# Position attention on 64x64 array tiles: score tiles beside max units, single-bank exponentials, partial sums kept as pairs

## The edit

Scores and max units contract over 64 partitions only: even blocks of 512 keys lie in partitions 0 to 63 and odd ones in 64 to 127, and the queries are in both halves. Each score tile is followed by a max unit that lies in the other half of the rows (`x` in the new strings), units run six ahead of the scores across step borders. Weighing is split by row halves too, into both banks of `acc`. Scores use three single banks, and ScalarE's exponentials are of one tile each instead of two. Four of the eight groups of GpSimd (0, 1, 4, 5) keep their pairs, so that the sums have twelve slots. The projection of the attention's result adds a second matmul. The queries move to another buffer, and the next image is loaded in four parts.

```diff
+DUO_GROUPS = (0, 1, 4, 5)
+AHEAD1 = 6
-PE_STEP1 = ("u0 s0 u1 p u0 s1 u1 s2 u0 u1 s3 w0 u0 u1 S w1 u0 s4 T u1 s5 u0 w2 A u1 u0 w3 u2 s6 s7 u1 u0 u2 w4 w5 "
...
+PE_STEP1 = ("P1 x x p x x x w x w x x w x S x w A x x w T x x w x x w x x w x x w m x x w x x w x x w x x w x x w "
+             "r x x w")
+HELD = {'mix': 6, 'sum': 7, 'attn': 2, 'row': 5}
...
+            def query_tile(c, lt, kc):
+                h = C * (kc % 2)
+                return q1[h:h + C, c * CHUNK + lt * P:c * CHUNK + (lt + 1) * P]
...
+            def score_tile(b, c, t):
+                pe.wait_ge(exp_done, exp_no(b, 1, c, t))
+                h, tile = C * (t % 2), pair_tiles(t // 2)[t % 2]
+                own = tile % QT
+                halves(score_bank(c, t), key_block(tile // QT)[:, own * P:(own + 1) * P],
+                       q1[h:h + C, chunk(c)]).then_inc(scores_ready, 1)
...
                 for t in (2 * q, 2 * q + 1):
-                    h = C * (t % 2)
-                    w, bank = (gt[:, t, :], par) if layer == 0 else (pt_ct[:, t, 0:C], 0)
-                    last = mm(acc[h:h + C, bank, :], w, probs[:, t % 8, :], start=(q == 0),
-                              stop=(q == PAIRS[layer] - 1))
+                    o = C * (t % 2)
...
+                        for h in (0, 1):
+                            r = slice(C * h, C * h + C)
+                            last = mm(acc[o:o + C, h, :], pt_ct[r, pair_tiles(q)[t % 2], 0:C], probs[r, t % 8, :],
+                                      start=first, stop=final)
...
-                for g in range(GROUPS):
+                for g in range(SLOTS):
                     j = 32 * (g % 4)
-                    last = mm(acc[j:j + 32, 1, :], ones[:, :], quads[:, g, :], start=(g < 4), stop=(g >= 4))
+                    last = mm(sum_bank(c)[j:j + 32, :], ones[:, :], slots(c, g)[:, 0, :], start=(g < 4), stop=(g >= SLOTS - 4))
...
-                    last = mm(mix_bank(c)[0:C, :], proj_p[:, :], pc[:, chunk(c - 1)])
+                    mm(mix_bank(c)[0:C, :], proj_p[:, :], pc[:, chunk(c - 1)], stop=False)
+                    last = mm(mix_bank(c)[0:C, :], proj_v[:, :], normed[:, :], start=False)
...
+                if g in DUO_GROUPS:
+                    nc.gpsimd.tensor_tensor(slots(c, SLOT[g], 2), *halves, ALU.add).then_inc(duo_ready, 1)
+                    return
...
+                        score_tile(b, c, t)
+                        for step, n in units_beside(c, t):
+                            max_unit(b, step, n)
...
+                nc.scalar.activation(probs[:, t % 8, :], score_bank(c, t), ACT.Exp).then_inc(exp_done, 1)
```

More of the change, by code:

```diff
@@ L52 @@
 QK_TAP = 1
-UNIT_TAPS = (9, 12, 15)
+UNIT_TAPS = (2, 10, 16)
 GROUPS = TILES[1] // GROUP
+DUO_GROUPS = (0, 1, 4, 5)
+SLOT = [g + sum(d < g for d in DUO_GROUPS) for g in range(GROUPS)]
+SLOTS = GROUPS + len(DUO_GROUPS)
+SLOT_RING = GROUPS + NCH
 PAIRS = (TILES[0] // 2, TILES[1] // 2)
 PAIRS_ALL = (PAIRS[0] + PAIRS[1]) * NCH
+EXPS = (PAIRS[0], TILES[1])
+EXPS_ALL = (EXPS[0] + EXPS[1]) * NCH
+AHEAD1 = 6
 TILES_ALL = (TILES[0] + TILES[1]) * NCH
 STEPS = 2 * NCH
-POOL_QUADS = (NCH - 1) * GROUPS + GROUPS // 2
+POOL_GROUPS = (NCH - 1) * GROUPS + GROUPS // 2
+QUADS = GROUPS - len(DUO_GROUPS)
+EVEN_QUADS = sum(g not in DUO_GROUPS for g in range(0, GROUPS, 2))
+POOL_QUADS = (NCH - 1) * QUADS + EVEN_QUADS
+DVE_QUADS = QUADS - EVEN_QUADS
 AHEAD = 5
@@ new lines, in plan_ring1, with give @@
+def plan_ring1():
+    last, free_at, plan = {0: None, 1: None, 2: None}, {0: 0, 1: 0, 2: 0}, {}
+    count = used = 0
+    def give(user):
+        nonlocal used
+        bank = min((i for i in last if free_at[i] <= used), key=lambda i: when[i])
+        plan[user] = (bank, last[bank])
+        last[bank], when[bank] = user, used
+        used += 1
+        free_at[bank] = used + HELD.get(user[1], 0) if isinstance(user[1], str) else used
+    when = {i: -3 + i for i in last}
+    for c in range(NCH):
+        for token in (PE_STEP1 if c < NCH - 1 else PE_LAST1).split():
+            t = 0 if token[0] == "P" else t + (token == "x")
+            for _ in range((token == "x") * (2 if c == 0 and t <= AHEAD1 else 1)):
+                if count < (NCH - 1) * TILES[1]:
+                    give((1 + count // TILES[1], count % TILES[1]))
+                    count += 1
+            if token == "m":
+                give((c, "mix"))
+            elif token == "S" and c:
+                give((c - 1, "sum"))
+            elif token == "A" and not c:
+                give((c, "attn"))
+            elif token == "r" and c < NCH - 1:
+                give((c + 1, "row"))
@@ L136, in plan_ring1 @@
     return plan
 RING1 = plan_ring1()
+FIRST_VISITS = {2: (((0, 0), (1, 0)), ((2, 0), (3, 0)))}
+FIRST_VISITS.update({c: (((0, c - 2), (2, c - 3)), ((1, c - 2), (3, c - 3))) for c in range(4, NCH)})
+FIRST_VISITS[3] = (((0, 1), (1, 1)),)
+FIRST_VISITS[4] = (((0, 2), (2, 1)), ((1, 2), (3, 1)))
+FIRST_VISITS[NCH - 1] += (((2, NCH - 3), (3, NCH - 3)),)
+FIRST_LATE = tuple((lt, kc) for kc in (NCH - 2, NCH - 1) for lt in range(QT))
+FIRST_ORDER = tuple(u for c in range(2, NCH) for visit in FIRST_VISITS[c] for u in visit) + FIRST_LATE
@@ L325, in pair_no, with exp_no, group_no @@
             return b * PAIRS_ALL + c * PAIRS[layer] + (layer * NCH * PAIRS[0] + q)
+        def exp_no(b, layer, c, k):
+            return b * EXPS_ALL + c * EXPS[layer] + (layer * NCH * EXPS[0] + k)
+        def group_no(b, c, g):
+            return b * POOL_GROUPS + c * GROUPS + (g if c < NCH - 1 else (g + 1) // 2)
         def quad_no(b, c, g):
-            return b * POOL_QUADS + c * GROUPS + (g if c < NCH - 1 else (g + 1) // 2)
+            some = range(0, g, 1 if c < NCH - 1 else 2)
+            return b * POOL_QUADS + c * QUADS + sum(i not in DUO_GROUPS for i in some)
         def step_no(b, layer, c):
@@ L363, in ring_bank, with row_bank, unit1, slots @@
             bank = RING1[user][0]
-            return ring[:, bank, :] if bank < 2 else acc[:, 1, :]
+            return ring[:, bank, :] if bank < 2 else work[:, 3, :]
+        def row_bank(c):
+            return ring_bank((c, "row")) if c else work[:, 0, :]
+        def unit1(n):
+            return n // 8, n % 8 ^ 1
+        def slots(c, i, n=1):
+            i = (c * SLOTS + i) % SLOT_RING
+            return quads[:, i:i + n, :] if i < GROUPS else spill[:, i - GROUPS:i - GROUPS + n, :]
+        def slots_free(b, c, g):
+            i = c * SLOTS + SLOT[g] + (g in DUO_GROUPS) - SLOT_RING
+            return b * NCH + i // SLOTS + 1 + 1 if i >= 0 else 0
+        def units_beside(c, t):
+            n = TILES[1] * c + t + AHEAD1
+            units = range(2 * t, 2 * t + 2) if n < 2 * AHEAD1 else range(n, n + 1)
+            return [(u // TILES[1] + 1, u % TILES[1]) for u in units if u < (NCH - 1) * TILES[1]]
+        def score_bank(c, t):
+            return work[:, (c * TILES[1] + t) % 3, :]
+        def key_block(kc):
+            h = C * (kc % 2)
+            return keys1[h:h + C, chunk(kc // 2)]
+        def pair_tiles(q):
+            i, j = q % QT, q // QT
+            return 2 * j * QT + i, (2 * j + 1) * QT + i
         def bank0(bank, c):
@@ L409, in _ @@
                     sp.wait_ge(y0_ready, duet_no(b, NCH // 2))
-                    sp.dma_start(x_in[0:C, :], x[b + 1]).then_inc(x_loaded, 16)
+                    for i in range(X_PARTS):
+                        if i >= X_PARTS // 2:
+                            done = (i - X_PARTS // 2 + 1) * (NCH // 2) - 1
+                            sp.wait_ge(exp_done, exp_no(b, 1, done, EXPS[1] + 2))
+                        sp.dma_start(x_in[0:C, i * part:(i + 1) * part], x[b + 1, :, i * part:(i + 1) * part])\
+                            .then_inc(x_part_in[i], 16)
                 for k in range(NCH // 2):
@@ L473, in quad @@
             def quad(b, c, g):
-                at = quad_no(b, c, g)
+                at, quads_done = group_no(b, c, g), quad_no(b, c, g)
                 slot = GROUP * (g % 2)
[L478 to L488, removed]
+                halves = probs[:, slot:slot + 2, :], probs[:, slot + 2:slot + 4, :]
+                pool.wait_ge(exp_done, exp_no(b, 1, c, GROUP * (g + 1) + 2))
+                if slots_free(b, c, g):
+                    pool.wait_ge(ones_done, slots_free(b, c, g))
+                if g in DUO_GROUPS:
+                    nc.gpsimd.tensor_tensor(slots(c, SLOT[g], 2), *halves, ALU.add).then_inc(duo_ready, 1)
+                    return
+                if quads_done:
+                    pool.wait_ge(quad_ready, quads_done)
+                nc.gpsimd.tensor_tensor(duos[:, :, :], *halves, ALU.add).then_inc(duo_ready, 1)
+                pool.wait_ge(duo_ready, at + 1 + 2)
+                nc.gpsimd.tensor_tensor(slots(c, SLOT[g])[:, 0, :], duos[:, 0, :], duos[:, 1, :],
                                         ALU.add).then_inc(quad_ready, 1)
@@ L513, in split_queries @@
                 if c == 0:
-                    pool.wait_ge(q1_zeroed, b + 1)
```

(161 more changed lines are left out.)

236 lines of the change are left out of this document (98 added, 138 removed).

## What the kernel has to compute

```python
p = bn_relu(conv3x3(x, w_pam1)); c = bn_relu(conv3x3(x, w_cam1))
q, k, v = wq @ p + bq, wk @ p + bk, wv @ p + bv     # 8, 8 and 64 channels
attn = softmax(q.T @ k)                             # 4096 x 4096 for each image
p = gamma_pa * (v @ attn.T) + p
c = cam(c, gamma_ca)                                # channel attention, 64 x 64
out = w_out @ (bn_relu(conv3x3(p, w_pam2)) + bn_relu(conv3x3(c, w_cam2))) + b_out
```

## Where the time went without the edit

| | |
|---|---|
| measured | 980.4 us |
| profiled execution, slowest core | span 978.2 us |
| TensorE busy over the span | 91% |
| VectorE, ScalarE, GpSimd busy | 70%, 51%, 56% |
| eight attention steps | about 176 to 446 us, and again for the second image |
| six stretches of 30 us, 236 to 416 us: VectorE busy | 137.2 of 180 us |
| the same: GpSimd busy, granted TensorE clock | 152.5 of 180 us, 1.00 |
| chain of waits by engine | TensorE 64%, VectorE 28%, ScalarE 3% |

### Profiler output for the unedited kernel

How to read it: one execution, slowest core, us unless ns; L and a number is a source line. 1 busy time by engine, 2 the same in 40 slices (tenths; PEclk the granted TensorE clock), 3 DMA queues, 4 the chain that set the end, 5 groups by cost and what they waited for, 6 DMA issues and landing times.

```text
span 978.2 us, 12808 instructions; the slowest of 8 cores (974.3 to 978.2 us)
## 1 busy us (share of the span) xinstructions
PE 886.3 (91%) x4908; PEld 419.7 (43%) x4916; DVE 683.0 (70%) x1088; ACT 496.7 (51%) x616; POOL 548.0 (56%) x330
## 2 busy tenths in 40 slices
PE   5999999798899889879989989989899899889897
PEld 2443465343334334324654436554333334333364
DVE  8689367878777777745677865678777777775543
ACT  6466522355455455445646663235455546445532
POOL 8523411589889888853211233119889888887500
PEclk9799999899999999999999999989999999999999
DMA  4000100000000000000000000000000000000001
GB/s 102 1 0 1 44 1 1 1 1 1 1 2 1 1 1 1 2 1 0 17 16 12 0 1 1 1 1 1 1 1 1 1 1 1 1 2 1 1 11 33
DMA packets 3196, 6.45 MB, mean 7 GB/s; under 512 B 1152, under 2 KB 1408, under 8 KB 3072
## 3 DMA queue, kind: packets, MB, share of 16 engines
q1 hardware_dynamic: 2912, 5.60, 2.6%
q10 hardware_dynamic: 224, 0.04, 0.0%
HBM read 3.54 MB, written 2.10 MB: 6 GB/s over the span
## 4 chain that ended last, share of the span: by engine, by line
PE 64%; DVE 28%; ACT 3%; issue 3%; POOL 1%; DMA 0%; another core or an unknown queue 0%; ACTq 0%
PE acc L539 30%; PE work L539 20%; PE ring L539 13%; DVE mx L1301 10%; DVE mx L1346 3%; DVE pc L1391 2%; DVE keys L1594 2%; DVE mx_cols L1316 1%; ACT coarse L1004 1%; ACT probs L1078 1%; DVE y_pad L1408 1%; DVE c_pad L1412 1%; DVE inv L1364 1%; DVE upper_lower L1374 1%; PE acc L847 1%
## 5 line engine op out<-in xcount | busy, mean ns | idle before, releaser
L1078 ACT ACTIVATE probs<-work 128x1024 f32<-128x1024 f32 x320 | 316.2, 1022 | 273.6 <-PE work L539 254.9
L1301 DVE TENSOR_REDUCE mx<-ring 128x1 f32<-128x512 f32 x414 | 272.8, 687 | 106.3 <-PE ring L539 100.6
L481 POOL TENSOR_TENSOR duos<-probs 128x1024 f32<-128x1024 f32 x120 | 282.6, 2355 | 79.6 <-ACT probs L1078 51.9
L539 PE MATMUL acc<-probs,pt_ct 128*64 128x512 f32 x1024 | 260.8, 598 | 3.7 <-ACT probs L1078 2.1
L539 PE MATMUL ring<-keys,qall 128*64 128x512 bf16 (+1 forms) x756 | 168.0, 390 | 14.3 <-DVE mx L1301 7.2
L488 POOL TENSOR_TENSOR quads<-duos 128x512 f32<-128x512 f32 x120 | 158.2, 1318 | 37.4 <-PE acc L539 29.0
L539 PE MATMUL work<-qall,keys 128*64 128x512 bf16 x1024 | 160.9, 387 | 0.0
L539 PEld LDWEIGHTS acc<-probs,pt_ct 128*64 128x64 f32 x1024 | 76.1, 137 | 80.1 <-issue 52.3
L539 PEld LDWEIGHTS ring<-keys,qall 128*64 128x64 bf16 (+1 forms) x764 | 54.1, 109 | 117.0 <-DVE mx L1301 66.5
L539 PEld LDWEIGHTS work<-qall,keys 128*64 128x64 bf16 x1024 | 69.1, 112 | 70.8 <-issue 40.4
L539 PE MATMUL work<-y_pad,w 128*128 128x512 f32 x288 | 89.1, 449 | 2.2 <-DVE y_pad L1399 2.2
(11 more groups left out here) (146 smaller groups left out, 912.0 us busy)
## 6 DMA issues: line engine op xcount, KB each, us to landing
out<-quads SPq DMA_DIRECT2D x16, 128.0 KB, 2.4
x_in<-in_x SPq DMA_DIRECT2D x4, 256.0 KB, 5.2
x_in<-in_x SPq DMA_DIRECT2D x1, 1024.0 KB, 8.7
pc<-in_w_c SPq DMA_DIRECT2D x1, 576.0 KB, 6.0
pc<-in_w_c2p SPq DMA_DIRECT2D x1, 288.0 KB, 6.3
pc<-in_w_c2c SPq DMA_DIRECT2D x1, 288.0 KB, 7.3
idn<-in_ident SPq DMA_DIRECT2D x1, 64.0 KB, 5.8
wi<-in_w_in ACTq DMA_DIRECT2D x1, 32.0 KB, 4.1
```

Source lines behind the costliest of these rows:

```text
L481: nc.gpsimd.tensor_tensor(duos[:, :, :], probs[:, slot:slot + 2, :], probs[:, slot + 2:slot + 4, :], ALU.add).then_inc(duo_ready, 1)
L539: return nc.tensor.matmul(o, a, r, start=start, stop=stop)
L1078: nc.scalar.activation(probs[:, s % 8:s % 8 + 2, :], work[:, s % 4:s % 4 + 2, :], ACT.Exp).then_inc(exp_done, 1)
L1301: v.tensor_reduce(mx[:, par, lt, kc:kc + 1], ring[:, bank, :] if isinstance(bank, int) else bank, AX.X, ALU.max).then_inc(max_done, 1)
```

## Timing with the edit

Run time went down by 0.83%.

The changed kernel takes 972.2 us (four runs, 971.75 to 972.67) against 980.4: a ratio of 0.9917, 95% interval 0.9900 to 0.9934. It is faster by 8 us, where 60 were forecast. The profiled execution has a span of 970.9 us, of 978.2 before.

The account below looks back on a forecast made before the run. TensorE's in-order string bounded the 34.7 us attention step; VectorE would become the limit at 30.6 us. Fourteen steps save 4.1 us each: 980.4 - 57 - 3 = 920 us, range 893 to 955.

Parts of the forecast that it names:

- The row halves of the array: Large attention step: unit and score on opposite row halves pass in one 0.22 us, 7 us less; weighings stay as they were.
- The rival: Row halves don't overlap: weighings 14 us more a step, steps some 49 us, kernel about 1190 us; chance of slower 0.09.
- TensorE's sum: Attention step: TensorE's in-order work, 31 us before, less 7, plus 0.44 for slots and 0.9 for projection: about 25.5 us.
- four more slots in the sums: Attention step, sums on TensorE: four added slots cost 0.44 us.
- VectorE's need of 26.5 us a step: Attention step: VectorE needs 137.2/180 of 34.7 = 26.5 us, 22 of it 32 reductions, and becomes the limit.
- fewer additions on GpSimd: Attention step: GpSimd's work falls from 29.3 to 24.1 us.
- A clock of 1.00: Attention steps: matmul paces of 0.22 us (two bf16) and 0.44 us (two fp32) used throughout, with no term for the clock.
- 30.6 us for a step: Large attention step falls from 34.7 to 30.6 us, some 4 us above VectorE's work, for waits on banks and weighings.
- smaller miss: Two free banks starve VectorE: steps of 33 us and 955 us in all; no chance of its own given.
- About 3 us of gain in the last steps, and none elsewhere: Each image's last step gains about 1 us, convolutions about nothing; 3 us taken off in the sum.

## Afterwards

### Why the prediction of 920 us was wrong

By a margin of 2% the measured 972.2 us count as the same time as the 980.4 before; the forecast put a chance of 0.04 on that and 0.87 on faster.

**The main cause.** Each step of the large attention has two instructions of VectorE with two SBUF inputs, the product of numerator and reciprocal and a four-column subtraction. In the changed kernel both begin just after a 2.35 us addition of GpSimd and don't end before it does: they take 2.47 and 2.31 us, where they took 1.29 and 0.32 before and take 0.69 and 0.18 with GpSimd idle. TensorE's next instruction waits for the result and for a bank that a reduction behind it on VectorE frees, and it stands 1.73 and 1.59 us. With both replaced by forms of one input the kernel took 917 us instead of 972.

**The row halves of the array: right.** It was forecast that a score tile and a max unit on opposite row halves pass in one 0.22 us, and that the weighings stay as they were. Four such matmuls started within 0.05 us, and a weighing took 1.04 us where its run took 1.08 before. The rival, that row halves don't overlap (1190 us; its 14 us more in each of sixteen steps would make about 1205), did not happen. One term of TensorE's sum was half of what it should be: four more slots in the sums were put at 0.44 us, and the eight matmuls that they add take 0.88 (923.25 to 924.13 in the changed kernel).

**VectorE's need of 26.5 us a step: the step that failed.** The forecast took VectorE's busy time over from the profile before, added 4 us for waits on banks, and had no term for TensorE standing behind a stretched instruction. But part of that busy time is not VectorE's own work: it is the rest of whatever GpSimd is doing when an instruction arrives, and that depends on the order of the step, which the change rewrote. VectorE was busy 28.4 us of a step, and TensorE stood 3.3 us behind the two instructions, so that steps took 33.5 to 35.0 us and not 30.6. This also turned the sign of another argument: fewer additions on GpSimd were counted as relief. With the four short additions put back alone the kernel took 933 us; so leaving them out cost 39 us, as the two instructions then met the beginning of long additions instead of their ends. That the length of GpSimd's running instruction is what counts, and not something in the two instructions, was shown by cutting its 2.35 us additions in two with VectorE untouched: the two then took 1.53 and 1.23 us, and the kernel 934 us.

**A clock of 1.00: missed.** The forecast took its paces from steps with a clock of 1.00. Behind the stall at the subtraction the granted clock fell to 0.50 for about 3.4 us in every second step, 1.4 us each, some 8 us in the kernel. With the subtraction replaced (944 us) or GpSimd's additions halved it did not fall in the steady steps.

**30.6 us for a step: near as a number, not for its reason.** With both instructions freed steps took 30.01 us. The forecast had VectorE as the limit there, some 4 us above its work. But VectorE was then busy 24.5 us of a step and TensorE 28.7, and with the reductions halved, 7.7 us less for VectorE, the step still took 29.04 us; there TensorE's own waits were for ScalarE's exponentials (1.4 us). That the number fits so well is in part luck. What holds the step at 29 us was not tried. The forecast's smaller miss, two free banks that starve VectorE and steps of 33 us, is near the length of the steps but has another cause: with the two instructions freed the banks were the same, and steps were 30.01 us.

**About 3 us of gain in the last steps, and none elsewhere: wrong by sign.** (The forecast gave the two last steps 1 us each and then took off 3.) They lengthened by 0.8 and 1.9 us; the product took 2.83 us there too, and TensorE waited 3.3 us for it. Another 3.5 us were lost outside the attention steps, most of them in the convolutions, and were not pursued.

The Trainium skill, "SBUF — State Buffer", section "SBUF: two separate sides", says that VectorE and GpSimd share a port pair as an exclusive lock: a VectorE instruction with two SBUF inputs and a GpSimd instruction that reads SBUF contend for it, and whichever starts first holds it for its whole length while the other blocks. The numbers agree: a subtraction of four columns ended 0.03 us after the 2.35 us addition that it had met, and one that began together with an addition took its 0.18 us. GpSimd pays as well: the addition behind the product took 1.59 us instead of 1.27.

### What to carry to other kernels

Busy time of a VectorE instruction with two SBUF inputs is a wait in disguise when GpSimd works: compare its mean with its time where GpSimd is idle, and don't carry it over to a new order of work. If such an instruction lies on the path of an in-order TensorE, or ahead of one that does in VectorE's own order, give it one input or an input in PSUM, or keep GpSimd's instructions short; a lighter GpSimd can be the worse neighbour, if its long instructions then start just before VectorE's. When an experiment shifts the order of events, as the halved reductions did, look up the suspect's duration in that run before reading its time.

### What the runs showed of the hardware

- A stall of TensorE of 1.59 us in an otherwise busy step was followed by a clock of 0.50 for about 3.4 us, but only in every second step of the same form; stalls of 1.73 us earlier in the steps were not. With the stall at the subtraction cut to 0.51 us (additions halved) the clock stayed at 1.00.
- A transpose within SBUF (0.69 us), a reduction of a PSUM bank (0.68) and an addition with one input in PSUM (0.69, begun 0.60 us before the end of one of GpSimd's additions) were not stretched beside GpSimd; the product of two SBUF inputs was, to 2.47 us.
